# Tower convolutions by five products per token pair, parity storage and normalisation on GpSimd

## The diff under test

Tokens of X and H are stored by parity (evens, then odds). For a pair of neighbouring tokens and taps w0, w1, w2, the middle product (even + odd) w1 is computed once; the even output adds odd_left w0 and odd (w2 - w1), the odd output adds even (w0 - w1) and even_right w2. So a unit takes 2 products of 128 pairs for the middle and 8 for the rest, in place of 12. The tap differences V and the sums of pairs are made on GpSimd, the middle products are copied from PSUM to SBUF by ScalarE, and VectorE adds them to the others, into a new SBUF buffer y. The square reads y, and the normalising multiply, now on GpSimd, reads y and writes z. Each convolution output has two PSUM banks for its main part and two for the middle, and TensorE runs a unit further ahead.

```diff
-LAG = 3
+LAG = 4
 RING = 4
+PAIRED = S // 2
 DENSE = 2
 SPARSE = B - DENSE
+
+
+def by_parity(ps):
+
+    return ps[:].rearrange("p (e j) -> p e j", e=2)
 
...
-        H = sb("hidden", [P, B, S + 2])
+        H = sb("hidden", [P, B, 2, PAIRED + 2])
         W = sb("conv_w", [P, LAYERS, 2, TAPS, D])
+        V = sb("conv_v", [P, LAYERS, 2, 2, D])
+        pair = sb("pair", [P, B, PAIRED])
+        both = sb("both", [P, 2, 2, D])
+        y = sb("y_tower", [P, RING, QT, D])
...
-            for s in range(B):
-                pool.wait_ge(mask_ready, s + 1)
-                pool.wait_ge(scaled0, s + 1)
-                pool.tensor_tensor(X[:, s, 1:S + 1], X[:, s, 1:S + 1], mask[:, s % RING, :], ALU.mult
-                                   ).then_inc(x_ready, 1)
-            with pool.Fori(0, LAYERS) as layer:
-                for s in range(B):
-
-                    pool.wait_ge(conv_done, layer * CONVS + s + 1).then_inc(pool_passed, 1)
-                    pool.tensor_tensor(X[:, s, 1:S + 1], X[:, s, 1:S + 1],
-                                       gb[:, 3, bass.ds(layer, 1)].to_broadcast([P, S]), ALU.add
-                                       ).then_inc(bias_added, 1)
+            def taps(layer):
+                pool.wait_ge(w_ready, layer + 1).then_inc(pool_passed, 1)
+                w = W[:, layer]
+                pool.tensor_tensor(V[:, layer], w[:, :, 0:3:2, :], w[:, :, 1:2, :].to_broadcast([P, 2, 2, D]),
+                                   ALU.subtract).then_inc(v_ready, 1)
+
+            def pairs(s, src):
+                pool.tensor_tensor(pair[:, s, :], src[:, s, 0, 1:PAIRED + 1], src[:, s, 1, 1:PAIRED + 1], ALU.add
+                                   ).then_inc(pair_ready, 1)
+
+            def normalise(layer, c):
+                at = layer * CONVS + c
+                pool.wait_ge(rstd_ready, at + 1).then_inc(pool_passed, 1)
+                if isinstance(at, int) and at < RING:
+                    pool.wait_ge(turned0, B)
+                else:
+                    pool.wait_ge(turned, at - RING + 1)
+                pool.tensor_tensor(z[:, c % RING], y[:, c % RING],
+                                   rstd[:, c % RING, :].unsqueeze(2).to_broadcast([P, QT, D]), ALU.mult
+                                   ).then_inc(z_ready, 1)
+
+            for s in range(B + 1):
+                if s < B:
+                    pool.wait_ge(mask_ready, s + 1)
+                    pool.wait_ge(scaled0, s + 1)
+                    pool.tensor_tensor(X[:, s, :, 1:PAIRED + 1], X[:, s, :, 1:PAIRED + 1],
+                                       mask[:, s % RING, :].rearrange("p (j e) -> p e j", e=2), ALU.mult
+                                       ).then_inc(x_ready, 1)
+                if s == 2:
+                    taps(0)
+                if s >= 1:
+                    pool.wait_ge(x_ready, s)
+                    pairs(s - 1, X)
+
+            for c in range(LAG - 1):
+                normalise(0, c)
+
+            def body(layer, last):
+                for k in range(CONVS):
+                    s = k % B
+                    if k < B:
+                        pool.wait_ge(conv_done, layer * CONVS + s + 1).then_inc(pool_passed, 1)
+                        pool.tensor_tensor(X[:, s, :, 1:PAIRED + 1], X[:, s, :, 1:PAIRED + 1],
+                                           gb[:, 3, bass.ds(layer, 1)].unsqueeze(2).to_broadcast([P, 2, PAIRED]),
+                                           ALU.add).then_inc(bias_added, 1)
+                        pool.wait_ge(hidden_ready, layer * B + s + 1).then_inc(pool_passed, 1)
+                        pairs(s, H)
+                    elif not last:
+                        pool.wait_ge(x_ready, B + layer * B + s + 1).then_inc(pool_passed, 1)
+                        pairs(s, X)
+                    if k == B and not last:
+                        taps(layer + 1)
+                    c = k + LAG - 1
+                    if c < CONVS:
+                        normalise(layer, c)
+                    elif not last:
+                        normalise(layer + 1, c - CONVS)
+
+            body(0, False)
+            with pool.Fori(1, LAYERS - 1) as layer:
+                body(layer, False)
+            body(LAYERS - 1, True)
...
                 n, s = c // B, c % B
                 at = layer * CONVS + c
                 src = H if n else X
-                if n:
-                    pe_.wait_ge(hidden_ready, layer * B + s + 1)
-                else:
-                    pe_.wait_ge(x_ready, layer * B + s + 1)
-                    if s == 0:
-                        pe_.wait_ge(w_ready, layer + 1)
-
-                if isinstance(at, int) and at < RING:
+                if c == 0:
+                    pe_.wait_ge(v_ready, layer + 1)
+                pe_.wait_ge(pair_ready, at + 1)
+
+                if isinstance(at, int) and at < 2:
                     pe_.wait_ge(z0_ready, B)
                 else:
-                    pe_.wait_ge(z_ready, at - RING + 1)
-                for q in range(QT):
-                    for t in range(TAPS):
-                        last = pe_.matmul(ps_y[c % RING][:, q, :], src[:, s, q * P + t:q * P + t + P],
-                                          W[:, layer, n, t, :], start=(t == 0), stop=(t == TAPS - 1))
+                    pe_.wait_ge(added, at - 1)
+                even, odd = src[:, s, 0], src[:, s, 1]
+                out, mid = ps_y[c % 2], ps_y[2 + c % 2]
+                for h in range(2):
+                    last = pe_.matmul(mid[:, h, :], pair[:, s, h * P:(h + 1) * P], W[:, layer, n, 1, :],
+                                      start=True, stop=True)
+                last.then_inc(both_done, 1)
+                for h in range(2):
+                    a = h * P
+                    pe_.matmul(out[:, h, :], odd[:, a:a + P], W[:, layer, n, 0, :], start=True, stop=False)
+                    pe_.matmul(out[:, h, :], odd[:, a + 1:a + 1 + P], V[:, layer, n, 1, :], start=False, stop=True)
+                    pe_.matmul(out[:, 2 + h, :], even[:, a + 1:a + 1 + P], V[:, layer, n, 0, :],
+                               start=True, stop=False)
+                    last = pe_.matmul(out[:, 2 + h, :], even[:, a + 2:a + 2 + P], W[:, layer, n, 2, :],
+                                      start=False, stop=True)
                 last.then_inc(conv_done, 1)
...
+            def keep_both(layer, c):
+                at = layer * CONVS + c
+                act.wait_ge(both_done, at + 1)
+                if not (isinstance(at, int) and at < 2):
+                    act.wait_ge(added, at - 1)
+                act.activation(both[:, c % 2], ps_y[2 + c % 2][:, 0:2, :], ACT.Copy).then_inc(both_ready, 1)
 
             def square(layer, c):
                 at = layer * CONVS + c
-                act.wait_ge(conv_done, at + 1)
-                if not (isinstance(at, int) and at < 2):
+                act.wait_ge(added, at + 1)
+                if isinstance(at, int) and at < 2:
+                    act.wait_ge(sumsq0_ready, B)
+                else:
                     act.wait_ge(sumsq_ready, at - 1)
-                act.activation(sq[:, c % 2, :], ps_y[c % RING][:].rearrange("p q d -> p (q d)"), ACT.Square
+                act.activation(sq[:, c % 2, :], y[:, c % RING].rearrange("p q d -> p (q d)"), ACT.Square
                                ).then_inc(sq_ready, 1)
...
-            square(0, 0)
-            root(0, 0)
-            square(0, 1)
-            root(0, 1)
-            square(0, 2)
+            for c in range(LAG):
+                if c >= 1:
+                    square(0, c - 1)
+                keep_both(0, c)
+                if c >= 1:
+                    root(0, c - 1)
 
             def body(layer, last):
                 for k in range(CONVS):
-                    c = k + LAG - 1
-                    if c < CONVS:
-                        root(layer, c)
-                    elif not last:
-                        root(layer + 1, c - CONVS)
+                    c = k + LAG
+                    on = layer if c - 1 < CONVS else layer + 1
+                    if not last or c - 1 < CONVS:
+                        square(on, (c - 1) % CONVS)
                     if k < B:
                         act.wait_ge(turned, layer * CONVS + k + 1).then_inc(act_passed, 1)
-                        act.activation(H[:, k, 1:S + 1], ps_t[k % RING][:], ACT.Relu,
+                        act.activation(H[:, k, :, 1:PAIRED + 1], by_parity(ps_t[k % RING]), ACT.Relu,
                                        scale=gb[:, 0, bass.ds(layer, 1)], bias=gb[:, 1, bass.ds(layer, 1)]
                                        ).then_inc(hidden_ready, 1)
-                    c = k + LAG
                     if c < CONVS:
-                        square(layer, c)
+                        keep_both(layer, c)
                     elif not last:
-                        square(layer + 1, c - CONVS)
+                        keep_both(layer + 1, c - CONVS)
```

(83 more changed lines are left out.)

## The computation

```python
def conv1d_same(x, w):
    return jax.lax.conv_general_dilated(x, w, window_strides=(1,), padding=[(1, 1)], dimension_numbers=('NWC', 'WIO', 'NWC'))
...
for i in range(W1.shape[0]):          # 8 layers, B, S, D = 8, 512, 128, float32
    r = x
    h = conv1d_same(x, W1[i])
    h = layer_norm(h, g1[i], b1[i], 1e-05)
    h = jax.nn.relu(h)
    h = conv1d_same(h, W2[i])
    h = layer_norm(h, g2[i], b2[i], 1e-05)
    x = h + r
...
h = h + attention(_layernorm(h))
h = h + experts(_layernorm(h))
```

## Baseline

| What | Value |
|---|---|
| Median of 3 runs (lowest to highest) | 1461.46 us (1460.9 to 1462.15) |
| The profiled execution, its own time | 1464.46 us |
| Span of the profiled execution | 1462.4 us |
| TensorE, its matmuls busy | 1319.9 us (90%) |
| TensorE, its weight loads busy | 816.9 us (56%) |
| VectorE busy | 1008.6 us (69%) |
| ScalarE busy | 694.9 us (48%) |
| GpSimd busy | 534.6 us (37%) |
| ScalarE square (L268), mean of one | 597 ns |
| ScalarE root (L273), mean of one | 297 ns |
| ScalarE relu (L291), mean of one | 762 ns |
| VectorE sum (L368), mean of one | 686 ns |
| VectorE reciprocal (L374), mean of one | 178 ns |

### Profiler output for the unedited kernel

The page is one execution under the profiler, slowest core; times in us unless marked ns, Lnnn a source line. Parts: engine busy times, 40 slices in busy tenths (PEclk is TensorE's granted clock), DMA queues, the critical chain, the costliest instruction groups (busy, mean ns, idle before and its releaser), DMA issues. The chain is left out here.

```text
span 1462.4 us, 26367 instructions
## 1 busy us (share of the span) xinstructions
PE 1319.9 (90%) x8628; PEld 816.9 (56%) x8628; DVE 1008.6 (69%) x2231; ACT 694.9 (48%) x1330; POOL 534.6 (37%) x607
## 2 busy tenths in 40 slices
PE   5999999999993799889898889897499999999995
PEld 5999999999991233333333333232255665444442
DVE  6566666666661788989788888884267775577775
ACT  3433443344333377767676767666244444222221
POOL 2211121112103312476767576644100000377774
PEclk9999999999995799999999999999599999999998
DMA  7960000000003334150514243200278888567798
GB/s 218 405 248 2 0 0 0 0 0 0 0 1 97 80 86 102 43 154 33 143 50 116 61 97 90 65 10 6 99 273 281 286 284 275 173 189 188 184 180 98
DMA packets 98283, 168.78 MB, mean 115 GB/s; under 512 B 18607, under 2 KB 59958, under 8 KB 94998
## 3 DMA queue, kind: packets, MB, share of 16 engines
q1 hardware_dynamic: 88982, 152.17, 33.4%
q0 software_dynamic: 9216, 15.58, 6.8%
HBM read 95.97 MB, written 74.97 MB: 117 GB/s over the span
## 5 line engine op out<-in xcount | busy, mean ns | idle before, releaser
L1206 DVE TENSOR_REDUCE nm<-ps_m 128x1 f32<-128x512 f32 x512 | 328.3, 681 | 69.5 <-PE ps_m L763 67.3
L946 ACT ACTIVATE ex<-ps_e 128x512 f32<-128x512 f32 x512 | 288.2, 597 | 112.9 <-PE ps_e L778 110.4
L763 PE MATMUL ps_m<-stack 96*128 96x512 bf16 x512 | 200.0, 396 | 41.5 <-DVE nm L1206 29.5
L1788 POOL DMA_INDIRECT got<-expert_out,idx x144 | 141.0, 979 | 260.2 <-DMA expert_out<-yt 216.7
L778 PE MATMUL ps_e<-stack 98*128 98x512 bf16 x512 | 196.2, 385 | 14.5 <-ACT ex L946 11.9
L209 PE MATMUL y<-conv_w,X 128*128 (+1 forms) x1536 | 183.1, 276 | 0.0
L209 PE MATMUL y<-conv_w,hidden 128*128 (+1 forms) x1536 | 182.0, 275 | 0.0
L161 POOL TENSOR_TENSOR X<-X,gb 128x512 f32<-128x512 f32 x64 | 66.4, 1038 | 306.0 <-PE y L209 306.0
L209 PEld LDWEIGHTS y<-conv_w,X 128*128 128x128 f32 x1536 | 178.0, 193 | 0.0
L209 PEld LDWEIGHTS y<-conv_w,hidden 128*128 128x128 f32 x1536 | 176.6, 192 | 0.0
L1073 POOL DMA_INDIRECT dispatched<-R,sidx x144 | 142.2, 987 | 55.6 <-issue 48.1
(11 more groups left out here) (208 smaller groups left out, 1966.3 us busy)
## 6 DMA issues: line engine op xcount, KB each, us to landing
dispatched<-zrow SPq DMA_DIRECT2D x48, 512.0 KB, 5.5
rows<-dispatched SPq DMA_DIRECT2D x32, 768.0 KB, 5.2
expert_out<-yt SPq DMA_DIRECT2D x32, 768.0 KB, 3.7
gates_spread<-dense_gates SPq DMA_DIRECT2D x128, 128.0 KB, 3.7
parts_scratch<-parts SPq DMA_DIRECT2D x32, 384.0 KB, 2.6
stack<-parts_scratch SPq DMA_DIRECT2D x32, 384.0 KB, 7.0
stack<-parts_scratch SPq DMA_DIRECT2D x32, 256.0 KB, 6.0
wgu<-in_experts_gu SPq DMA_DIRECT2D x64, 128.0 KB, 2.1
```

The source lines that it names most:

```text
L763: pe.matmul(ps_m[M_BANK[u]][:], stack[par][2 * mp_][0:KT, h, q * P:(q + 1) * P], stack[par][2 * mp_ + 1][0:KT, h, :], start=True, stop=Tru ...
L946: act.activation(ex[:, 4 * (c % 2) + u % 4, :], ps_e[u % 2][:], ACT.Exp, scale=float(HD) ** -0.5).then_inc(exp_done, 1)
L1206: dve.tensor_reduce(nm[:, g % 2, u:u + 1], ps_m[M_BANK[u]][:], AX.X, ALU.max, negate=True).then_inc(max_ready, 1)
L1788: pool.indirect_dma_start(got[m % NG][:, k, :], None, dram["rows_y"], bass.IndirectOffsetOnAxis(ap=idx[:, m, k:k + 1], axis=0)).then_inc(g ...
```

## Measured

The edit saved 3.7% of the run time.

The changed kernel takes 1405.87 us (median of 4 runs, 1405.28 to 1409.43), the one before 1461.18 us (4 runs beside it); the ratio is 0.9625, with a 95% interval of 0.9608 to 0.9642. That is 55.3 us less.

The account below looks back on a forecast made before the run. The prediction took TensorE to set the pace in the tower, if the other engines keep up: 1461.5 us, less 57 for the removed products, plus 6 for stalls, start and end, gives 1410 us, range 1402 to 1436 us.

Parts of the forecast that it names:

- The main cause: TensorE in the tower: 4 of 28 records a unit go, 3.12 to 2.67 us, so 128 units save 57 us.
- The step on the other engines: Units beside TensorE's 2.67 us: VectorE 2.3 us (second half of a layer), ScalarE about 2.1, GpSimd tightest at 2.7 to 2.9.
- ScalarE's new copy: ScalarE, each unit: a copy of 256 columns, estimated at 0.45 us.
- GpSimd's unit: GpSimd's bias add, multiply and sum of pairs: 2.7 to 2.9 us in a layer's first half, about 1.8 in the second.
- a lag of some 0.3 us a unit: GpSimd falls behind over eight units in a layer's first half and makes it good in the second.
- the 3 us by which z is ready: Roughly 3 us by which z is ready ahead of its turn, in which GpSimd's lag should fit.
- The set-off of 6 us: Taken off the 57 us saving: 3 us for partial GpSimd stalls, 3 us for a longer start and last chain.
- stalls in the tower: Partial stalls at GpSimd, put at 3 us.
- start and end: A longer start and a longer last chain of the kernel, put at 3 us together.
- The strongest way to the other side: GpSimd as the bound: about 51 us a layer, 3.2 a unit, time near 1472 us; chance of slower 0.05.
- The prices that it lists: GpSimd as the bound: 1.28 us a multiply, 0.73 a sum of pairs, 1.2 a bias add, 0.2 a hand-over.

## Review

### Why the prediction was right, and where its steps were off

**The main cause.** TensorE sets the pace of the tower, and the change takes 4 of 28 matmul records a unit from it. Records take 0.111 us before and after (1799 and 1800 in 200 us), a unit 3.12 us before and 2.67 after, and 128 units save 57 us; the kernel went from 1461.2 to 1405.9 us. With the two middle products of each unit issued twice and the rest of the change kept, it took 1462.7 us, a ratio of 1.0003 to the kernel before.

**The step on the other engines.** The prediction said that VectorE and ScalarE would fit into 2.67 us and GpSimd just so. All three did: TensorE had no idle time from 100 to 300 us. That they fit is needed: with the normalising multiply back on VectorE the kernel took 1417.5 us. The multiply was not a load that VectorE could not carry in the second half of a layer (it kept 2.66 us a unit there); it lacked the slack to take in the centring of the next layer's weights, once in each of seven layers, for some 9.5 us in all. ScalarE's new copy was put at 0.45 us and took 0.37.

**GpSimd's unit was put too high.** The prediction gave 2.7 to 2.9 us in the first half of a layer, and a lag of some 0.3 us a unit that fits into the 3 us by which z is ready. It was 2.59 us when GpSimd had ready work, against TensorE's 2.67, so no lag grew. The 3 us had no row behind them, but the size was right: with 0.64 us more GpSimd work a unit, z was ready 3.1 us ahead at the start of the last layer's first half, and that lead was used up after six units. The step that failed is adding durations: instructions that follow at once start 0.04 to 0.1 us before the one ahead has ended by its record. On GpSimd 2.71 us of durations were 2.59 us of time, on VectorE 2.95 were 2.66.

**The set-off of 6 us was too large.** For stalls in the tower 3 us were taken off, and the trace has one of 0.5 us, at 46 us. For start and end another 3: the convolutions start 1.1 us later (36.73 against 35.63 us), and from the last pair of transpose groups issued in one run to attention's first copy it is 7.7 us in place of 6.9. So 2.4 us stand against the 6. Besides, TensorE ran its first convolutions faster in the profiled execution. The windows from 36 to 40 us of the kernel before, and then those of the kernel after:

```profile
36.00:38.00 2.00, 2.00 (x12) 2.00 (x11) 0.00 (x0) 0.78 (x1) 2.00 (x3) 0.50 1.00 404
38.00:40.00 2.00, 2.00 (x15) 2.00 (x15) 0.00 (x0) 0.00 (x0) 0.96 (x1) 0.76 1.03 412
```

```profile
36.00:38.00 2.00, 1.66 (x15) 1.66 (x16) 1.13 (x2) 1.50 (x3) 2.00 (x3) 1.00 1.03 418
38.00:40.00 2.00, 2.00 (x21) 2.00 (x20) 0.53 (x1) 0.09 (x1) 2.00 (x3) 1.00 1.02 408
```

A granted clock of 0.50 is the 1.2 GHz level, 1.00 the 2.4 GHz level. The first 72 records took 9.7 us before, against 8.0 at 0.111 us each. These 1.7 us are luck as far as the runs show, and no effect of the change: the changed kernel with only the scaling of the weights' mean moved to ScalarE had a granted clock of 0.73 and 0.50 in the same two windows and took 1405.06 us in that execution. In all, attention's first copy comes 441.86 - 385.28 = 56.6 us earlier, near 57 - 2.4 + 1.7 = 56.3. The smaller set-off is why 1405.9 us and not the 1410 of the prediction came out.

**The strongest way to the other side was named on the right engine, with the smaller of its two costs.** The prediction feared GpSimd as a bound by the sum of its work, 51 us a layer and a time near 1472 us. (The prices that it lists give 49.8 us a layer; with the tap differences, 1.28 us measured, which it does not list, they give 51.) GpSimd's sum over the layer does not matter: 36 us more of it in the second halves left the time at 1407.7 us. Its sum over the first half matters a little: with 0.64 us more a unit there GpSimd's unit is 3.18 us, and in the last layer, which has no centring, this lag cost TensorE 1.1 us. But that kernel took 1445.5 us, 38 us more by the ratios. In the seven layers with a centring TensorE kept its pace until one small VectorE instruction of the centring, 0.17 us before, lasted 5.17 us, until GpSimd's unbroken run ended; each time TensorE lost some 5.3 us. When ScalarE made that small scaling instead, the next VectorE instruction waited and went from 0.96 to 5.74 us, and the kernel still took 1441.7 us.

The changed kernel itself has a little of this. The two VectorE instructions of the centring take 0.37 and 1.75 us there, where they took 0.17 and 0.96. Its timeline, at the centring:

```profile
104.88 1.71 DVE L397 TENSOR_TENSOR conv_w<-conv_w,wmean 128x768 f32 x1
105.73 1.35 POOL L174 TENSOR_TENSOR pair<-hidden 128x256 f32<-128x256 f32 x1
```

VectorE's instruction begins while GpSimd is at its bias add (104.74 to 105.78 us) and ends 0.8 us after that; GpSimd's sum of pairs, else 0.64 us, lasts 0.71 us longer. The times fit each having waited for the other. The Trainium skill, "SBUF — State Buffer", section "SBUF: two separate sides", says that the two engines share a pair of SBUF ports as an exclusive lock, taken against GpSimd by a VectorE instruction with two SBUF inputs or in a 2-port mode, and that "the other fully blocks". The trace agrees in kind: the addition into y, which has one input in PSUM, keeps 0.69 us beside GpSimd, while the multiply put back on VectorE, with both inputs in SBUF, took 0.69 us where GpSimd was idle and 1.08 beside it. The runs show more than one instruction's wait, though: 5.17 us pass over seven GpSimd instructions in a row. Why VectorE got its turn sooner in the changed kernel, where GpSimd's instructions also follow closely, the runs don't settle, and that the ports are the cause is the page's account, which no run here isolates.

### What to carry to other kernels

Where one engine has no idle time in a stretch, count its records: the share of them that a change removes is the gain, if every other engine's unit, measured from start to start of its instructions and not by summed durations, stays below the new pace. Look then at the rare work between the units (here the centring, once a layer), for it needs slack on its engine. Before giving GpSimd more, compare how long VectorE's instructions last beside a busy GpSimd and without it. Here additions and multiplies with both inputs in SBUF and a small scaling grew, while reductions and reciprocals, also in SBUF, did not. Whether gaps left in GpSimd's run would cure it, no run shows.

### What the runs showed of the hardware that was not expected

- A VectorE instruction of 128 x 6 elements, all in SBUF, lasted 5.17 us in place of 0.17 while GpSimd ran seven instructions without a break; an addition of 128 x 768 lasted 5.74 us in place of 0.96. A reduction of 128 x 768 kept 0.92 us beside the same GpSimd work.
- Instructions with ready operands start before the last one's record has ended: 1.00 us from start to start for 1.04 us of duration on GpSimd, about 0.6 for 0.69 on VectorE.
- Squaring 512 columns took ScalarE 0.60 us from PSUM and 0.63 us from SBUF.
- After a wait of 3.4 us TensorE had a granted clock of 0.59 and 0.56 in the next two windows of 2 us, so each such stall cost 5.3 us. After waits of 1.3 us, in the kernel with the multiply on VectorE, the granted clock stayed at 1.00.
